# The fourth level of a gated stack: roundings, norms and silu on ScalarE, context ahead, four lanes at the end

### What does this kernel compute?

```python
x = x + jnp.tanh(g_ffn[1]) * _L1_ffn_ref(_layernorm(x, axis=-1), ...)    # 8 experts, top 2
...
x = x + jnp.tanh(g_ffn[2]) * _L2_ffn_ref(_layernorm(x, axis=-1), ...)    # 8 experts of 512, top 2, GELU
x = x + jnp.tanh(g_xattn[3]) * _L3_xattn_ref(_layernorm(x, axis=-1), ctx_2048, mask_BxS2_if0, ...)
x = x + jnp.tanh(g_ffn[3]) * _L3_ffn_ref(_layernorm(x, axis=-1), ...)

def _L3_xattn_ref(...):      # embeds = norm of x, patch_embeds = the context
    h = rmsnorm(embeds, g_res)
    h = jnp.einsum('bld,ed->ble', h, W_in) + b_in
    h_patch = rmsnorm(patch_embeds, g_init)
    return _hnet_depool(h, h_patch, patch_lens)   # a scan over patches, rows of it picked, + h

def _act_quant(x):
    scale = 127.0 / jnp.clip(jnp.max(jnp.abs(x), axis=-1, keepdims=True), 1e-05)
    xq = jnp.clip(jnp.round(x * scale), -128.0, 127.0) / scale
    return x + jax.lax.stop_gradient(xq - x)
...
gate = jax.nn.silu(_bitlinear(x, w_gate))         # _bitlinear: _act_quant(x) times ternary weights
up = _bitlinear(x, w_up)
return _bitlinear(gate * up, w_down)
```

### Which lines change?

The expert results are added straight to X: U, the normed input of the experts, is added with its gate once for a group of four (`x_base`, for both expert parts), and the gate's tanh goes into the token's expert weights (`gate_pick`). That leaves U free behind it, and the context rows of all eight groups of level 4 are kept there (`RR`), with no wait for an earlier group. All norm outputs of level 4 go from DVE to ACT. Both roundings, by adding and taking away a large constant, move too: the first one's scaling from DVE and the taking away from POOL, all to ACT. POOL's clip at 127 is left out. Groups 4 to 7 use the Silu function of ACT, and have a lane each, with buffers in places that the blocks leave free at their end; groups 0 to 3 stay in two lanes with tanh. The fetches are a chain of their own, with 8 buffers for the first half and 16 for the second.

```diff
+        self.gy[1] += [self.CF[:, 256 * i:256 * i + 256] for i in range(8)]
         self.experts = ((self.WB[:, 0:4096], self.WB[:, 4096:6144], 256), (self.KF[:, 0:4096], self.WB[:, 0:4096], 512))
 
         CF, QF, WB = self.CF, self.QF, self.WB
         self.wt = CF[:, 3072:3840].bitcast(BF16).rearrange("p (n w) -> p n w", n=3)
         self.GM, self.DD = CF[:, 3840:4352], CF[:, 5376:5888]
-        self.RR = [CF[:, 4352:4864], CF[:, 4864:5376]]
         self.UP, self.CX = VSF[:, 0:512], VAF[:, 0:1024].rearrange("p (b d) -> p b d", b=4)
         self.W3 = QF[:, 4096:5632].rearrange("p (n w) -> p n w", n=3)
         KF = self.KF
-        self.xf3 = [QF[:, 0:512], KF[:, 4096:4608]]
-        self.hT = [QF[:, 512:1024], KF[:, 4608:5120]]
+        lanes = ((QF, 0, QF, 1024, QF, 3072), (KF, 4096, QF, 4096, KF, 5120), (WB, 0, WB, 1024, WB, 3072), (KF, 0, KF, 1024, KF, 3072))
+        self.xf3 = [F[:, o:o + 512] for F, o, *_ in lanes]
+        self.hT = [F[:, o + 512:o + 1024] for F, o, *_ in lanes]
         self.qn = [a[:, 0:256].bitcast(BF16) for a in self.hT]
         self.qT = [a[:, 256:512].bitcast(BF16) for a in self.hT]
-        self.H = [[QF[:, o + 512 * j:o + 512 * j + 512] for j in range(4)] for o in (1024, 4096)]
-        self.q2 = [a.bitcast(BF16).rearrange("p (k w) -> p k w", k=4) for a in (QF[:, 3072:4096], KF[:, 5120:6144])]
+        self.H = [[F[:, o + 512 * j:o + 512 * j + 512] for j in range(4)] for _, _, F, o, _, _ in lanes]
+        self.q2 = [F[:, o:o + 1024].bitcast(BF16).rearrange("p (k w) -> p k w", k=4) for _, _, _, _, F, o in lanes]
         self.q2T = [[h[:, 0:256].bitcast(BF16) for h in hs] for hs in self.H]
-        self.sil = [self.AT, self.OE]
+        self.sil = [self.AT, self.OE, self.HB[:, 0:2, :], self.HB[:, 2:4, :]]
         self.EB = self.r32[:, :, :].rearrange("p a b -> p (a b)").bitcast(BF16)[:, 0:512].rearrange("p (k t) -> p k t", k=4)
         self.ws = self.small[:, 2, :]
...
+    def RR(self, g):
+
+        return self.U[:, 4 * g:4 * g + 4, :]
...
+        def base():
+            d = inc("dve", "x")
+            do("x_base", g=g, gi=E.gi, need=(xs(b0, 4), us(b0, 4), t_tg), done=d)
+            for j in range(4):
+                x_done[b0 + j] = d
 
         def n9(j):
...
                 E.sorted[h] = tuple(E.scattered), ("placed", P.count["placed"])
                 E.end(h)
 
-        return [*([n0] if E.i else []), n1, n2, n3, n4, n5, n6, n7, n8, *[(lambda j=j: n9(j), lambda: got["p"]) for j in range(4)]]
+        return [*([n0] if E.i else []), n1, n2, n3, n4, n5, n6, n7, n8, *[(lambda j=j: n9(j), lambda: got["p"]) for j in range(4)], (base, ())]
...
+    def gy_at(i, b):
+        return b - 16 if i and b >= 16 else b % 8
 
     def fetch(E, b, free):
-        k = b % 8
+        k = gy_at(E.i, b)
         do("fetch", i=E.i, b=b, k=k, need=E.stored[b // 16], free=(free, gy_free[E.i][k]))
         return dma(f"dma_gy{E.i}{k}", 2)
 
     def combine(E, b, t):
         d = inc("dve", "x")
-        do("combine", i=E.i, b=b, k=b % 8, need=(t, x_done[b], u_done[b], t_tg), gi=E.gi, done=d)
-        x_done[b] = u_done[b] = gy_free[E.i][b % 8] = d
+        k = gy_at(E.i, b)
+        do("combine", i=E.i, b=b, k=k, need=(t, x_done[b]), done=d)
+        x_done[b] = u_done[b] = gy_free[E.i][k] = d
...
-        for k in range(2):
-            free |= {f"{n}{k}": w for n in ("rr", "hT", "xf", "qn", "sil0", "sil1", "sc")}
-            free |= {(n, k, j): w for n in ("h", "q2") for j in range(4)}
         tok = {}
+
+        def lane(k, w):
+            free.update({f"{n}{k}": w for n in ("hT", "xf", "qn", "sil0", "sil1", "sc")})
+            free.update({(n, k, j): w for n in ("h", "q2") for j in range(4)})
+
+        lane(0, w)
+        lane(1, w)
 
...
             def c3():
-                got["s"] = norm_in(("CX", 0), 4, got["c"], rms=True)
+                got["s"] = norm_in(("CX", 0), 4, got["c"], rms=True, by="act")
 
...
             def c5():
-                t = norm_out(got["s"], ("UP", 0), free["up"])
+                t = norm_out(got["s"], ("UP", 0), free["up"], by="act")
                 free["cx"] = t
...
             def c7():
-                if g > 1 and ("added", g - 2) not in tok:
-                    return False
                 u = use(misc(), "dve")
-                do("pick_rows", k=g % 2, use=u, need=(got["gm"], got["d"]), free=(free[rr], tok["row0"]))
+                do("pick_rows", g=g, use=u, need=(got["gm"], got["d"]), free=tok["row0"])
                 free["dd"] = free["gm"] = u.full
                 tok["r", g] = u.drained
 
             return [c0, c1, c2, c3, c4, c5, c6, c7]
 
         def own(g):
-            k = g % 2
+            k, silu = (g % 2, False) if g < 4 else (g - 4, True)
             b0 = 4 * g
             got = {}
             f = lambda name: f"{name}{k}"
 
             def x0():
...
+                got["s"] = norm_in(("X", b0), 4, xs(b0, 4), twice="both", by="act")
 
             def x1():
-                got["x"] = norm_out(got["s"], ("xf3", k), free[f("xf")])
+                got["x"] = norm_out(got["s"], ("xf3", k), free[f("xf")], by="act")
...
                 free[f("qn")] = u.full
-                free[f("rr")] = tok["added", g] = d
                 for j in range(4):
...
-                got["s"] = norm_in(("X", b0), 4, xs(b0, 4))
+                got["s"] = norm_in(("X", b0), 4, xs(b0, 4), by="act")
 
             def f1():
-                t = norm_out(got["s"], ("xf3", k), free[f("xf")])
+                t = norm_out(got["s"], ("xf3", k), free[f("xf")], by="act")
                 got["sc"] = inc("dve", "q_in")
                 got["q"] = inc("dve", "q_in")
-                do("quant_in", k=k, need=t, free=(free[f("sc")], tok["ws"]), sc=got["sc"], done=got["q"])
+                do("quant_in", k=k, silu=silu, need=t, free=(free[f("sc")], tok["ws"]), sc=got["sc"], done=got["q"])
+                got["sc"] = got["q"]
 
             def f2():
-                t = inc("pool", "qn")
-                do("quant_int", k=k, need=got["q"], free=free[f("qn")], done=t)
+                t = inc("act", "qn")
+                do("quant_int", k=k, need=(got["q"], tok["const"]), free=free[f("qn")], scaled=inc("act", "q_scaled"), done=t)
                 got["q"] = free[f("xf")] = t
 
...
                 sl = f(f"sil{j % 2}")
-                ua, ub = use(misc(), "dve"), use(misc(), "dve")
-                t = inc("act", "q_tanh")
+                ua, ub = use(misc(), "act" if silu else "dve"), use(misc(), "dve")
+                t = ua.drained if silu else inc("act", "q_tanh")
                 m = inc("dve", "q_max")
-                do("q_up", k=k, j=j, ua=ua, ub=ub, need=(got["qT"], tok["wt"]), tanh=t, sc=got["sc"], at_free=free[sl], h_free=free["h", k, j], done=m)
+                do("q_up", k=k, j=j, silu=silu, ua=ua, ub=ub, need=(got["qT"], tok["wt"]), tanh=t, sc=got["sc"], at_free=free[sl], h_free=free["h", k, j], done=m)
                 if j == 3:
...
                 t2 = inc("dve", "h_rounded")
-                got["q2", j] = inc("pool", "h_int")
+                got["q2", j] = inc("act", "h_int")
...
+        return setup, context, own, lane
+
+    setup, context, own, lane = layer3(after_a2)
     ring[1] = misc_turn[1] = 8
-    lanes = [[], []]
-
-    def results(g):
-        got = {}
-
-        def fetched(b):
-            got[b] = fetch(E2, b, after_a2)
-
-        return [*[(lambda b=b: fetched(b), ()) for b in range(4 * g, 4 * g + 4)],
-                *[(lambda b=b: combine(E2, b, got[b]), lambda b=b: got[b]) for b in range(4 * g, 4 * g + 4)]]
+    got2, added2 = {}, set()
+
+    def fetch2(b):
+        k = gy_at(1, b)
+        if any(gy_at(1, c) == k and c not in added2 for c in range(b)):
+            return False
+        got2[b] = fetch(E2, b, after_a2)
+        return None
+
+    def add2(b):
+        if b not in got2:
+            return False
+        combine(E2, b, got2[b])
+        added2.add(b)
+        return None
 
     def half(h):
+        if h:
+            gy_free[1][8:] = [E2.done[1]] * 8
+            lane(2, E2.done[1])
+            lane(3, E2.done[1])
+        chain([(lambda b=b: fetch2(b), ()) for b in range(16 * h, 16 * h + 16)], 1)
+        lanes = [[], []] if h == 0 else [[], [], [], []]
         for g in range(4 * h, 4 * h + 4):
-            add(lanes[g % 2], [*results(g), *own(g)], 1)
+            add(lanes[g % len(lanes)], [*[(lambda b=b: add2(b), lambda b=b: got2.get(b, ())) for b in range(4 * g, 4 * g + 4)], *own(g)], 1)
 
     chain([*setup, *[f for g in range(NG) for f in context(g)]], 1)
     chain([*blocks(E2, 0, t_2["w"], after_a2, bank), lambda: half(0), *blocks(E2, 1, t_2["w"], after_a2, bank), lambda: half(1)])
...
         v.wait_ge(v.step(e.reciprocal(s1, s0)))
-        v.wait_ge(v.done(e.tensor_tensor(T, T, wide(s1), ALU.mult), s.done))
+        v.wait_ge(s.need)
```

(145 more changed lines are left out.)

### Where does the old version spend its time?

How to read it: one execution, slowest core, us unless ns; L and a number is a source line. 1 busy time by engine, 2 the same in 40 slices (tenths; PEclk the granted TensorE clock), 3 DMA queues, 4 the chain that set the end, 5 groups by cost and what they waited for, 6 DMA issues and landing times. The chain is left out here.

```text
span 2407.4 us, 42348 instructions
## 1 busy us (share of the span) xinstructions
PE 1726.3 (72%) x14895; PEld 1218.7 (51%) x14902; DVE 1379.3 (57%) x4069; ACT 953.7 (40%) x1904; POOL 751.6 (31%) x1131
## 2 busy tenths in 40 slices
PE   2668879999688888898977874673681397874323
PEld 1335547667466666454544663552441386763211
DVE  4556664442477676475665445443864523658666
ACT  3335443333256665453433442341440264642112
POOL 4322100100522221234332116215516402253663
PEclk9868889999799888897888897786665598996555
DMA  6536555300255454221211122543530222120100
GB/s 176 119 78 125 105 178 156 70 1 1 44 113 103 92 99 77 87 49 46 52 48 52 40 66 66 124 105 125 121 71 32 78 64 69 63 71 27 35 27 9
DMA packets 189757, 184.46 MB, mean 77 GB/s; under 512 B 29509, under 2 KB 177925, under 8 KB 183557
## 3 DMA queue, kind: packets, MB, share of 16 engines
q1 hardware_dynamic: 180540, 145.04, 26.1%
q10 hardware_dynamic: 816, 19.92, 2.7%
q0 software_dynamic: 8192, 16.79, 2.4%
HBM read 119.47 MB, written 80.74 MB: 83 GB/s over the span
## 5 line engine op out<-in xcount | busy, mean ns | idle before, releaser
L2067 DVE TENSOR_REDUCE mneg<-psb 128x4 f32<-128x512 f32 (+1 forms) x576 | 386.6, 685 | 242.1 <-PE psb L1678 206.2
L2457 ACT ACTIVATE HB<-psb 128x512 f32<-128x512 f32 x384 | 222.3, 596 | 228.6 <-PE psb L1678 193.9
L1678 PE MATMUL psb<-K,Q 96*128 96x128 bf16 x1280 | 188.3, 249 | 66.2 <-DVE mneg L2067 27.2
L2677 POOL TENSOR_SCALAR rs<-mv 128x2 f32<-128x2 f32 (+1 forms) x96 | 22.7, 237 | 663.8 <-DVE mv L2027 655.3
L2457 ACT ACTIVATE HB<-psb,bias 128x512 f32<-128x512 f32 x192 | 131.5, 685 | 204.6 <-PE psb L1678 168.8
L1678 PE MATMUL psb<-Q,K 99*128 99x128 bf16 x1280 | 146.7, 246 | 88.3 <-DMA Q<-mT 87.1
L1678 PEld LDWEIGHTS psb<-K,Q 96*128 96x128 bf16 x1280 | 112.0, 111 | 122.5 <-issue 55.3
L1678 PEld LDWEIGHTS psb<-Q,K 99*128 99x128 bf16 x1280 | 108.6, 112 | 123.1 <-issue 108.4
L1678 PE MATMUL psb<-HB,VA 128*9 128x128 f32 (+1 forms) x2560 | 149.8, 313 | 13.0 <-issue 9.6
L1678 PE MATMUL psb<-KS,Q 96*128 96x128 bf16 x1024 | 150.0, 237 | 12.0 <-DVE mneg L2067 11.9
L1678 PE MATMUL psb<-K 128*128 128x256 f32 x576 | 152.7, 411 | 3.6 <-issue 2.6
(11 more groups left out here) (432 smaller groups left out, 4049.5 us busy)
## 6 DMA issues: line engine op xcount, KB each, us to landing
tok_rows<-in_zero ACTq DMA_DIRECT2D x16, 1152.0 KB, 31.1
K<-sc_k SPq DMA_DIRECT2D x32, 384.0 KB, 5.1
Q<-sc_q SPq DMA_DIRECT2D x32, 384.0 KB
sc_q<-comp SPq DMA_DIRECT2D x48, 192.0 KB, 2.2
K<-tok_rows SPq DMA_DIRECT2D x72, 128.0 KB
y_rows<-K SPq DMA_DIRECT2D x72, 128.0 KB
sc_q<-comp SPq DMA_DIRECT2D x48, 128.0 KB, 2.1
vraw<-in_ctx SPq DMA_DIRECT2D x48, 128.0 KB, 6.8
```

What stands on the lines that cost most here:

```text
L1678: return pe.e.matmul(out, w, x, start=start, stop=stop, skip_group_check=True)
L2067: t = e.tensor_reduce(m.mneg[:, s.b % 4, s.i * A.per:(s.i + 1) * A.per], PSB[s.use.bank].rearrange("p (h k) -> p h k", h=A.per), AX.X, ALU ...
L2457: a.done(act(m.HB[:, s.slot, :], PSB[s.use.bank], ACT.Exp, bias=bz), s.use.drained)
L2677: then(e.tensor_scalar(r0, var, EPS, None, ALU.add))
```

### How long did it take before?

| what | value |
|---|---|
| median of 3 runs | 2389.68 us (2386.49 to 2404.02) |
| profiled execution | 2409.28 us, its span 2407.4 us |
| mean granted clock of TensorE | 0.813 |
| PE busy | 1726.3 us (72%) |
| DVE busy | 1379.3 us (57%) |
| ACT busy | 953.7 us (40%) |
| POOL busy | 751.6 us (31%) |

### Faster or slower?

The kernel now needs 2.7% less time.

The kernel after takes 2334.05 us, the median of 4 runs (2327.3 to 2341.26), where the one before takes 2394.19 us (2386.49 to 2404.02, 4 runs). The ratio is 0.973, with a 95% interval of 0.9698 to 0.9762: faster by 60 us. The profiled execution took 2332.09 us, its span is 2330.3 us, 77.1 us shorter than the span before. The profiled execution before was 15 us longer than its median, so of these 77 us some 17 are a difference between single executions, and no row says in which stage they lie.

A forecast was written before the change was run, and what follows sets the result against it. VectorE was taken to pace the 227 us tail: 54 us less work and waiting cut from 67 to 34 make it 87 shorter; less 10 us of block delay, net 77 of 2390 gives 2310 us, range 2265 to 2350.

The forecast's parts named there:

- Work taken off VectorE: Behind the last store of expert results, VectorE's 159.8 us of work loses 54 us, and 106 stay.
- the norm outputs: Behind the last store, the groups' norm outputs leave VectorE: 7.3 + 5.8 us less work.
- the scaling: In level 4's input rounding, the scaling leaves VectorE: 5.2 us less work.
- the third operation of each combine: Behind the last store, each combine loses its third operation: 6.6 us less work for VectorE.
- two thirds of the (1 + tanh) products: Behind the last store, two thirds of these products leave VectorE, at 8.2 us a lane: 10.9 us less.
- The context work: Level 4's context work for three groups, 18.3 us of VectorE, can run earlier, while the experts compute.
- Waiting halved by four lanes: Behind the last store, four lanes and short ScalarE roundings about halve VectorE's 67 us of waiting, to 34.
- Tail: From the last store of expert results to the end: 140 us in place of 227, 87 less.
- Delay of the blocks by ScalarE: In the last expert blocks, ScalarE's added norms and roundings cost 10 us of delay.
- the strongest way to the other side: ScalarE's added work delays every block, the tail stays bound by one group's waits: about 2415 us; slower by over 1%: 0.03.

The follow-up runs named there:

- context first: The kernel after, with level 4's context steps given priority over the lanes and two added buffer conditions for groups 4 and 5: ratio 0.9761 to the kernel before, 2331.09 us.

### Why was the prediction right in its sum and wrong in its steps?

**The cause.** The change made the kernel 60 us faster (2394.19 to 2334.05 us) in two places. One is the tail behind the last store of expert results, 227.8 us before and 178.9 after. The cause there is less work for VectorE: 159.75 us before, 108.07 after, with the same idle time around it (67 and 71 us). The largest part is the move of norm outputs and roundings off VectorE and GpSimd: with those alone put back VectorE has 25.0 us more to do, the tail is 206.2 us, and the kernel is slower by 1.27% of the kernel before, 30 us (20 by the medians alone). The new sum is 6.3 us of VectorE's work, and the (1 + tanh) products went from 16.4 to 5.4 us by their rows, without a run of their own. The other place is upstream: with the new sum of the expert results alone, in the kernel before, the first expert store of level 3 comes 37.6 us earlier and the kernel is 1.2% faster, 28 us. Most of that is the order of the steps that came with it, not the work saved.

**Work taken off VectorE: right in its total, with some luck.** The prediction took 54 us off VectorE's 159.8 us in the tail, and 106 were to stay. 108.07 stayed. Of the terms, the norm outputs (13.1 us), the scaling (5.2), the third operation of each combine (6.6) and two thirds of the (1 + tanh) products (10.9) went as forecast. The context work did not: all 18.3 us of three late groups were to go ahead of the last store, but two context rows still came behind it, at 2252 and 2299 us, and by the rows only about 8 us of that work are gone. The total came out all the same, as other steps, which the prediction did not count, fell ahead of the store in the new order: the context rows of six groups were added to X behind it before the change, those of four after it.

**Waiting halved by four lanes: wrong, and this is the step that failed.** The prediction halved VectorE's 67 us of idle time, to 34, for four lanes and for short roundings. It was 71 us. Roundings did get short, 0.71 us against an estimate of 0.7, and VectorE's wait for the down products fell from 25.6 us to 8.8. All waits but those for expert results fell from 66 to 40 us. But they are 44 us with two lanes in place of four, and 36 with four lanes and the long roundings of GpSimd, so neither of the two reasons is needed for it by itself. And a new wait of 30.5 us took the place of what was won: GpSimd issues the second half's 32 fetches in one run of 40 us, 1.25 us each, and the planner put adds of late groups into VectorE's order as soon as their fetches were planned, without regard to when they land. VectorE did nothing but three pairs of such adds from 2156 to 2188 us, with ready products of groups 2 and 3 behind them. With adds planned at their landing VectorE's idle time is 45 us, the tail 151.2 us and the kernel 29 us faster (a ratio of 0.9611; 18 us by the medians alone). With two lanes in place of four the kernel took a ratio of 0.968 to the kernel before, not above the 0.973 of four lanes.

**Tail: mis-sized.** From both, the tail was to be 87 us shorter and was 49.

**Delay of the blocks by ScalarE: about the size, with the cause open.** 10 us were forecast and 16.1 measured. The new sum alone, without any work moved to ScalarE, has 14.1 of them (275.6 against 261.5 us), and with the moves put back there are 5.4 left (266.9). Both kernels have an order of their own, so the cause isn't settled.

**Upstream: missed.** The prediction had nothing in front of the blocks, and 44.3 us came from there. It is not mainly less work. With level 2's sum in the old arithmetic and all steps in the new order, 31.4 of the 44.3 us stay. In level 2's attention, before any expert result is added, VectorE has 227.05 us of work after the change and 225.71 before, and the stretch is 342 us in place of 369. VectorE's order is the old one up to 1093 us, where the first new addition of U to X stands, and another one behind it. Why that order is the better one is not shown, nor which of the new steps and costs makes it.

**The sum.** By the spans, -44.3 upstream, +16.1 in the blocks and -48.9 in the tail make -77.1 us; the prediction had none, +10 and -87, which is -77 too. Two errors of 44 and 38 us cancelled, which is luck: without the upstream gain the time would have been some 44 us longer than 2334, and outside the range up to 2350. That the spans give the forecast 77 us to the microsecond is luck as well, as the profiled execution before was 15 us over its median; the medians differ by 60.

**Against the strongest way to the other side.** ScalarE's work was to delay every block while the tail stays bound by one chain. The first came at most in small part (16 us), and the second didn't: in the tail's last 130 us VectorE is busy for 90.

**Silu.** One more table load, of 1283 ns, is all that the change of function costs: there are 19 loads before and 20 after, and around the new one the activation before it ends at 2255.89 us and the next starts at 2257.20. The Trainium skill, "ScalarE: Activation LUTs", section "What ACT_TABLE_LOAD costs", states about 1283 ns for the load and about 1380 ns more for a drain at each switch. For the load the trace agrees; the drain does not show in it, and the measurement decides. The same page's section "Rules for kernel authors" in the Trainium skill budgets about 0.3 us for an ACTIVATE and 0.83 ns for each element, an estimate of 0.72 us for 512 elements; the trace has 0.71 us for the rounding of 128x512. The Trainium skill, "GPSIMD Engine Reference", section "4.1 Engine selection", has one-input elementwise work on GpSimd at roughly line rate. The rounding there, a minimum and an addition from float32 to bfloat16 in one instruction, took 1.94 us, 2.7 times ScalarE's time for its own addition alone, and 3.7 times the 0.53 us of VectorE's two operations on a float32 tile of that size; the measurement decides.

### What carries over to other kernels?

In a kernel whose engines run a fixed order, an instruction that waits for a DMA can hold ready work that stands behind it, here for 30 us, so it should enter the order by the time at which its data lands, not by the time at which its DMA is issued; look at the longest idle gap of the pacing engine and ask what ready work stands behind the waiting instruction. Here four lanes gave nothing over two while such a wait stood at their head. And where a planner makes the order, compare landmarks of stages that the change should not touch before crediting the time to its meaning: here some 31 of the 77 us that the span lost came with another order and no less work.

### What did the runs show that was not expected?

An indirect fetch holds GpSimd for 0.95 us and the next starts 0.30 us later, so 32 of them are 40 us in which nothing else of GpSimd runs.

VectorE's work behind the last store was 106 to 109 us in four kernels whose tails were 151 to 179 us long (the change, two lanes, adds at their landing, context first): the tail's length there followed the waits, not the work. Where work was taken off or put back it followed the work: VectorE's idle time was 67 to 73 us with 160, 153, 133 and 108 us of work.

Six kernels with the same steps up to the first expert store reached it between 1873.8 and 1883.7 us, so a difference under 10 us at such a landmark, from one profiled execution each, can't be read.
